# A two-layer AdaLN transformer with routed experts on one core: other orders for layer 0's batchwise routing and layer 1's head, leading parts sent first

## The chip, the core and the metric

The kernel runs on one core of a Trainium2 chip. The core has a matrix engine (TensorE; PE for its matmuls, PEld for its weight loads), VectorE (DVE), ScalarE (ACT), GpSimd (POOL) and SyncE (SP), each with a queue of its own that is worked off in order, and 16 DMA engines that all queues share. Engines wait for one another by semaphores only. The metric is the device time of one execution in microseconds; the output must be the reference's.

## The reference, cut

Two layers on x of 2 batches x 512 tokens x 256 columns. Each layer: a modulation vector from a small condition, a normalised and modulated attention with 16 heads of 16 columns under a causal mask, and a mixture of experts to which each token is routed (layer 0: 8 experts, 2 per token; layer 1: 16 experts, 4 per token).

```python
mod = (_silu(L0_c) @ L0_wmod).reshape(2, 6, 1, -1)        # sa, ca, ga, sb, cb, gb
h = _layernorm(x) * (1 + ca) + sa
x = x + ga * attention0(h)                                # softmax(q k / 4) v, then Wo
h = _layernorm(x) * (1 + cb) + sb
scores = h @ gate_w.T + gate_b + bias
top_scores, top_idx = jax.lax.top_k(scores, 2)
out = sum over the 2 experts of softmax(top_scores) * (silu(h @ w1.T + b1) @ w2.T + b2)
x = x + gb * out
... # layer 1 likewise: own modulation, biases in attention, an RMS norm, gated experts, top 4
```

## The kernel before, in words

One program per engine, written out by hand: each engine's block is Python that emits instructions in the order in which it runs, so the order of lines is the order of the queue. `l` is the layer, `b` the batch, `P` = 128, `TB` = 4 tiles of 128 tokens in a batch, `NG` = 8 groups of four heads (0 to 3 are batch 0).

**Queries and keys.** `fill(l, n)` is one of 12 projections (queries, keys and values by batch and half); ACT's `move_fill` writes each query or key result once as float32 and once as the leading bfloat16 part (part 0, semaphore `qkf_ready`), and DVE's `split_fill` works out parts 1 and 2 by three instructions (`parts_ready`). `spread_unit` (line 460) then copies six parts per side, 128 KB each, from `parts` to `big`, where four heads can be read side by side: SP sends the query side of units 0 and 1, POOL the key side of 0 and 1 and both sides of units 2 and 3. Of the six copies three are of part 0, two of part 1 and one of part 2 (`QSIDE`, `KSIDE`). They are all sent once `parts_ready` says that the split is done. One unit is two groups of heads.

**Attention.** Scores by query (line 1613) give row maxima (DVE, line 1115), which are split, turned (1651), moved (`move_maxima`, 1128) and sent by SP as two more rows of the query side (`send_maxima`, line 495, 4 KB each, `big<-mT`). Scores by key of a group (1633) wait for those rows; ACT takes the exponents (818), PE weighs the values (1663) and turns the context (1675).

**Routing of layer 0, batch by batch.** After the loop over groups PE runs, for batch 0: `weigh_values` of group 7, `turn_batch(0, 2, 0)` (1540) between its blocks, `gates` (1751), `turn_context`, `ranks` (1759 to 1766), `turn_batch(0, 1, 1)`, `project(0, 1)` (1555, batch 1's attention output), `places` (1778). DVE's `choose`, `slots_of_batch`, `mark_places` and `table_of_batch` stand between them. The table (`tokens_ready`) lets POOL gather the token rows of the 30 expert tiles (`gather`, 686; batch 0 has tiles 0 to 14, `PART` = 15). Ahead of its first gather POOL also waits for `zeroed`: five zero writes by SP (`zero_sums`), two of them of 1152 KB into `sums`.

**Steps of layer 0's mixture.** The 30 tiles go through PE in 33 steps, each with a turn (1816), a hidden matmul (1834), a second turn (1843) and an output matmul (1855) of four successive tiles. DVE copies the two turned results of each step (1416, 1424), ACT the activation (876) and the output (897), SP stores each output tile (574). POOL's `gather(i)` waits until PE has turned tile i-4. Between the steps stand: batch 1's turn, gates, ranks and places; layer 1's modulation (`modulation_columns`, 1512, and `modulation_rows`, 1523, on a table that SP loads at line 567); POOL's `gather_result` (618) for batch 0's 8 result gathers, which DVE's `combine` (1004 to 1014), `statistics` and `normalise` turn into layer 1's input of batch 0; and the first four fills of layer 1.

**Layer 1's head.** After the last step SP and POOL spread unit 0, POOL gathers batch 1's 8 results, DVE combines them between the row maxima of groups 0 and 1, and `normalise(1, 0, 1)` lets PE turn batch 1 and run fills 6 to 11.

## Time and profile before

| | us |
|---|---|
| median of 3 timed runs (651.01 to 653.05) | 651.03 |
| the profiled execution | 652.26 |
| its span, first to last instruction | 650.4 |
| PE busy (3222 matmuls) | 522.7 (80%) |
| DVE busy (860 instructions) | 365.9 (56%) |
| POOL busy (240 instructions) | 236.7 (36%) |
| mean granted TensorE clock | 0.894 of 2.4 GHz |

By stage of the span: layer 0's attention to about 144 us, routing and its mixture to 273, layer 1's head to 336, its attention and routing to 463, its mixture to the end. Idle time of PE is what to look for: PE carries 60% of the chain of work that ended last, DVE 14%, DMA 13%. A busy share over the whole span hides that PE stands still for long stretches in a few places, and that its clock is granted at half for some time around each of these. How to read the rows: a row of the timeline has the start, the duration, the engine and line, and in brackets how long the engine stood idle before it and who ended that.

### The profile page before, as it was taken

To read this page: it belongs to the slowest core of one execution; us is meant where nothing else is said; L and a number is where in the kernel's file an instruction comes from. 1 tells how busy PE (TensorE), PEld (TensorE's weight loads), DVE (VectorE), ACT (ScalarE), POOL (GpSimd) and SP (SyncE) were. 2 spreads that over 40 slices of the span, in tenths; PEclk is the share of its full clock that TensorE was granted. 3 is DMA by queue.
4 is the path that set the end of the run, shared out by engine and by line. 5 is a ranking of instruction groups with operands and counts; after the bars stand their busy time and mean duration, and the time that the engine had idled before them with its cause. 6 is when DMAs were issued, how large, how long until landed. Compare 5 with 4: busy or idle time off the path is not lost.

```text
span 650.4 us, 9921 instructions
## 1 busy us (share of the span) xinstructions
PE 522.7 (80%) x3222; PEld 346.1 (53%) x3222; DVE 365.9 (56%) x860; ACT 247.1 (38%) x546; POOL 236.7 (36%) x240
## 2 busy tenths in 40 slices
PE   4888879988699976933979888744699999999960
PEld 3454546556577855612545454544556666666630
DVE  4538777645563545446666853579754444444425
ACT  1415546652132311500346557422334444444430
POOL 2213031010532452142201610050357777777640
PEclk9979889996699987965989989975799999999995
DMA  8787162094422341395253633271124444444435
GB/s 289 90 98 97 18 133 27 28 367 176 121 91 66 108 129 50 77 167 120 39 61 51 179 132 134 106 305 47 41 56 83 82 75 80 77 79 80 66 51 192
DMA packets 36627, 69.32 MB, mean 107 GB/s; under 512 B 7140, under 2 KB 29108, under 8 KB 35688
## 3 DMA queue, kind: packets, MB, share of 16 engines
q0 software_dynamic: 14832, 32.00, 26.7%
q1 hardware_dynamic: 21464, 36.69, 18.5%
q8 instruction: 29, 0.48, 0.3%
q14 instruction: 14, 0.11, 0.1%
q10 hardware_dynamic: 288, 0.05, 0.0%
HBM read 39.84 MB, written 16.01 MB: 86 GB/s over the span
## 4 chain that ended last, share of the span: by engine, by line
PE 60%; DVE 14%; DMA 13%; issue 5%; POOL 4%; ACT 3%; SPq 1%; POOLq 0%; DVEq 0%; ACTq 0%
PE bank L1834 15%; PE bank L1855 9%; PE bank L1663 5%; PE bank L1633 4%; DMA big<-mT 4%; PE bank L1613 4%; DVE mx L1115 3%; PE bank L1555 3%; PE bank L1816 3%; PE bank L1843 2%; DMA big<-parts 2%; POOL ptm L618 2%; PE bank L1778 2%; PE bank L1831 2%; DMA ptm<-token_rows,token 2%
## 5 line engine op out<-in xcount | busy, mean ns | idle before, releaser
L1115 DVE TENSOR_REDUCE mx<-bank 128x4 f32<-128x512 f32 (+2 forms) x96 | 97.9, 1040 | 43.6 <-PE bank L1616 43.1
L1834 PE MATMUL bank<-big,ptm 128*128 x308 | 116.6, 502 | 0.0
L818 ACT ACTIVATE ptm<-bank 128x512 f32<-128x512 f32 x160 | 92.7, 597 | 62.2 <-PE bank L1636 59.6
L686 POOL DMA_INDIRECT ptm<-token_rows,token x77 | 77.0, 1000 | 97.8 <-DVE token L1344 47.3
L1613 PE MATMUL bank<-big 96*128 96x128 bf16 (+3 forms) x256 | 66.6, 326 | 29.7 <-DMA big<-parts 15.0
L460 POOL DMA_DIRECT2D big<-parts x72 | 38.6, 544 | 131.1 <-DVE parts L1036 78.1
L696 POOL DMA_INDIRECT sums<-ptm,token x47 | 74.2, 1579 | 31.4 <-ACT ptm L897 28.8
L1855 PE MATMUL bank<-big,ptm 128*128 (+1 forms) x308 | 80.4, 383 | 0.4 <-DVE ptm L1424 0.4
L1633 PE MATMUL bank<-big 98*128 98x128 bf16 (+3 forms) x256 | 68.3, 311 | 14.0 <-DMA big<-mT 9.9
L1834 PEld LDWEIGHTS bank<-big,ptm 128*128 128x128 f32 x308 | 56.0, 198 | 26.0 <-issue 23.5
L1436 DVE TENSOR_SCALAR tok<-bank 128x256 f32<-128x256 f32 x47 | 20.0, 425 | 78.0 <-PE bank L1834 58.3
L1855 PEld LDWEIGHTS bank<-big,ptm 128*128 128x128 f32 (+1 forms) x308 | 53.3, 193 | 6.6 <-issue 1.0
L1616 PE MATMUL bank<-constb 128*128 128x128 bf16 x256 | 54.4, 238 | 0.0
L1613 PEld LDWEIGHTS bank<-big 96*128 96x128 bf16 x256 | 27.4, 107 | 47.9 <-issue 37.4
L880 ACT ACTIVATE ctxden<-tok 128x256 f32<-128x256 f32 x47 | 19.6, 417 | 86.7 <-DVE tok L1436 86.7
L1633 PEld LDWEIGHTS bank<-big 98*128 98x128 bf16 x256 | 25.6, 100 | 45.9 <-ACT ptm L818 18.0
L1816 PE MATMUL bank<-consts,ptm 128*128 128x128 f32 x154 | 31.6, 289 | 22.0 <-DMA ptm<-token_rows,token 21.1
L1636 PE MATMUL bank<-constb 128*128 128x128 bf16 x256 | 49.1, 225 | 0.0
L614 POOL TENSOR_TENSOR rstd<-vareps,neghalf 128x4 f32<-128x4 f32 x8 | 8.5, 1065 | 103.2 <-DVE vareps L982 103.2
L1663 PE MATMUL bank<-ptm,big 128*32 128x128 f32 (+3 forms) x512 | 42.6, 450 | 1.5 <-issue 1.5
L1816 PEld LDWEIGHTS bank<-consts,ptm 128*128 128x128 f32 x154 | 21.6, 149 | 32.5 <-DMA ptm<-token_rows,token 13.6
L1843 PEld LDWEIGHTS bank<-consts,ptm 128*128 128x128 f32 (+1 forms) x154 | 20.8, 136 | 27.3 <-issue 24.5
(178 smaller groups left out, 847.1 us busy)
## 6 DMA issues: line engine op xcount, KB each, us to landing
big<-parts POOLq DMA_DIRECT2D x72, 128.0 KB, 5.4
big<-in_moe_dram SPq DMA_DIRECT2D x1, 6144.0 KB, 19.3
big<-in_moe_dram POOLq DMA_DIRECT2D x1, 4096.0 KB, 15.5
results<-ptm SPq DMA_DIRECT2D x30, 128.0 KB, 1.7
big<-in_moe_dram SPq DMA_DIRECT2D x1, 3456.0 KB, 17.6
big<-parts SPq DMA_DIRECT2D x24, 128.0 KB, 6.3
sums<-zeros SPq DMA_DIRECT2D x2, 1152.0 KB, 7.8
modbc<-modulation_rows SPq DMA_DIRECT2D x2, 1024.0 KB, 4.6
```

What stands on the lines that cost most here:

```text
L686: nc.gpsimd.indirect_dma_start(out=xt[:, i % 4, :], out_offset=None, in_=(halves[i // PART] if l == 0 else tokens_dram)[:, :], in_offset=b ...
L696: nc.gpsimd.indirect_dma_start(out=acc[i % 2][:, :], out_offset=bass.IndirectOffsetOnAxis(ap=token[:, i:i + 1], axis=0), in_=yt[:, i % 4, ...
L818: nc.scalar.activation(dst, src, ACT.Exp).then_inc(b_exp[l], 1)
L1115: nc.vector.tensor_reduce(mx[:, g % 2, :].rearrange("p (j i) -> p j i", j=HG)[:, j0:j0 + n, i], a_view(c), AX.X, ALU.max).then_inc(a_max[l ...
L1613: nc.tensor.matmul(dst[:, j, :], qr[u][0:SROWS, hl, i * P:(i + 1) * P], kr[u][0:SROWS, hl, 0:w], start=True, stop=False)
L1616: last = nc.tensor.matmul(dst[:, j, w - P:w], ident_b, causal_b, start=False, stop=True)
L1633: nc.tensor.matmul(ps[4 + c % 2][:, col:col + S - k * P], kr[u][0:MROWS, hl, k * P:(k + 1) * P], qr[u][0:MROWS, hl, k * P:S], start=True, ...
L1636: last = nc.tensor.matmul(ps[4 + c % 2][:, col:col + P], causal_b, ident_b, start=False, stop=True)
L1663: last = nc.tensor.matmul(ps[6][32 * j:32 * j + 32, k * P:S], vaug[:, b * TB + k, hg * HG + j, :], pt[:, g % 2, j, PK[k]:PK[k] + S - k * P ...
L1816: last = nc.tensor.transpose(stage_bank(l, 0, off)[:, k * P:(k + 1) * P], xt[:, r, k * P:(k + 1) * P], ident)
L1834: last = nc.tensor.matmul(dst, xtT[:, off % 2, k, :], moe_w1(l, k, e), start=False, stop=(k == KD - 1))
L1855: last = nc.tensor.matmul(dst, hidT[0:HK[l], off % 2, k, :], moe_w2(l, k, e), start=False, stop=(k == 1))
```

## The change

Orders only; no arithmetic is added or taken away.

- `spread_unit`: the three copies of part 0 are sent after `qkf_ready`, the other three after `parts_ready`, on both layers.
- SP: the 2.3 MB of zero writes (`zero_sums(1)`) go behind the loads of layer 1's modulation table and projection weights; the modulation rows are stored at tile 8, not 16; unit 0's query side of layer 1 is sent at tile 26 of the result stores, not after them.
- Batch 0's turn and its ACT copy move into the last group's loop; then PE runs gates, `weigh_values`, ranks, `turn_context`, `modulation_columns(1)`, `places`, the turn, and `project(0, 1)` last. DVE takes `modulation_columns(1)` and `table_of_batch(0)` ahead of `residual(1)`. PE's `modulation_rows(1)` moves from step 12 to step 0, DVE's from 14 to 2; batch 1's routing moves one or two steps forward.
- POOL gathers results 4 to 7 one tile earlier (23, not 24) and takes `inverse_root(1, 0, 0)` one tile later (28, not 27); DVE's `combine`, `statistics`, `normalise` of layer 1's batch 0 move one or two steps forward, PE's turn from step 28 to 26 and the fills from steps 29 to 32 to steps 27, 28, 30 and 31.
- Layer 1's head: DVE takes all maxima of group 0 ahead of `combine`, and two of group 1 ahead of `normalise`; PE turns the maxima ahead of batch 1.

The diff, cut to its lines and what stands beside them:

```diff
--- before.py
+++ after.py
@@ -374,7 +374,7 @@
 
-columns_bank = [ps[7], ps[0]]
+columns_bank = [ps[7], ps[2]]
 rows_bank = [[ps[6], ps[7]], [ps[2], ps[1]]]
@@ -426,6 +426,7 @@
 SIDES_FIRST = 4
+FILL_STEPS = [12, 13, 15, 16]
 
@@ -455,8 +456,10 @@
         dst, side = ((qr, QSIDE), (kr, KSIDE))[n]
-        eng.wait_ge(parts_ready[l], 2 * u + n + 1)
-        for r in range(TERMS):
+        eng.wait_ge(qkf_ready[l], 2 * u + n + 1)
+        for r in sorted(range(TERMS), key=lambda r: side[r]):
+            if side[r] == 1 and side.index(1) == r:
+                eng.wait_ge(parts_ready[l], 2 * u + n + 1)
             issue.dma_start(dst[u][r * HD:(r + 1) * HD, :, :],
@@ -520,7 +523,8 @@
     for l in range(2):
-        spread_unit(sp, nc.sync, l, 0, (0,), spread[0])
+        if l == 0:
+            spread_unit(sp, nc.sync, 0, 0, (0,), spread[0])
         spread_unit(sp, nc.sync, l, 1, (0,), spread[1])
@@ -559,21 +563,23 @@
             zero_sums(0)
-            zero_sums(1)
             nc.sync.dma_start(big[:, 0:spare], dram["moe0"]).then_inc(ld_w_lo[0], 16)
...
             nc.sync.dma_start(wqkv[:, :, :], dram["wqkv"][1]).then_inc(ld_wqkv[1], 16)
+            zero_sums(1)
             store_rows(1)
...
                 nc.sync.dma_start(results[i // PART][i % PART * P:(i % PART + 1) * P, :], yt[:, i % 4, :]).then_inc(y_kept[i % 4], 16)
-                if i == PART + 1:
+                if i == 8:
                     keep_rows(1)
+                if i == SLOTS_T[0] - 4:
+                    spread_unit(sp, nc.sync, 1, 0, (0,), spread[0])
             continue
@@ -711,10 +717,10 @@
                         pool.wait_ge(y_kept[r], 16 * len(range(r, PART, 4)))
-                if i in (PART + 7, PART + 9):
-                    for n in range((i - PART - 7) * 2, (i - PART - 7) * 2 + 4):
+                if i in (PART + 7, PART + 8):
+                    for n in range((i - PART - 7) * 4, (i - PART - 7) * 4 + 4):
                         gather_result(n)
-                if i == PART + 12:
+                if i == PART + 13:
                     inverse_root(1, 0, 0)
@@ -824,10 +830,10 @@
                     move_transposed(0, 1, [0])
+                if l == 0 and p == NG - 1 and c == 7:
+                    move_transposed(0, 2, [0])
             if l == 1 and p == NG - 2:
                 move_transposed(1, 1, [0])
-        if l == 0:
-            move_transposed(0, 2, [0])
         move_context(NG - 1)
@@ -911,18 +917,18 @@
                 act_step(0, s)
-                if s == 3:
+                if s == 0:
+                    move_modulation(1)
+                if s == 2:
                     move_transposed(0, 2, [1])
-                if s == 7:
+                if s == 6:
                     exponents_of_gates()
-                if s == 13:
-                    move_modulation(1)
-                if s == PART + 13:
+                if s == PART + 11:
                     move_transposed(1, 0, [0])
...
                     act.wait_ge(rows_kept, 32)
-                if s >= PART + 14:
-                    move_fill(1, s - PART - 14)
+                if s - PART in FILL_STEPS:
+                    move_fill(1, FILL_STEPS.index(s - PART))
             continue
@@ -1154,25 +1160,24 @@
         else:
+            for c in range(NA):
+                maxima(0, c)
+            split_maxima(0)
             combine(0, 2)
-            maxima(0, 0)
-            maxima(0, 1)
+            move_maxima(0)
             combine(0, 3)
             statistics(1, 0, 1)
-            for c in range(2, NA):
-                maxima(0, c)
-            split_maxima(0)
+            maxima(1, 0)
+            maxima(1, 1)
             normalise(1, 0, 1, measured=True)
             split_fill(1, 6)
-            move_maxima(0)
-            maxima(1, 0)
+            maxima(1, 2)
             split_fill(1, 7)
-            maxima(1, 1)
             split_fill(1, 8)
-            maxima(1, 2)
-            split_fill(1, 9)
         for c in range(3, NA):
             maxima(1, c)
+            if (l, c) == (1, 3):
+                split_fill(1, 9)
         split_maxima(1)
@@ -1367,13 +1372,14 @@
             choose(0)
-            context(NG - 1)
             slots_of_batch(0)
...
             mark_places(0)
+            context(NG - 1)
             tiles_of_experts(PART)
+            modulation_columns(1)
+            table_of_batch(0)
             residual(1)
-            table_of_batch(0)
             statistics(0, 1, 1)
@@ -1461,33 +1467,32 @@
                     second_norm(1)
-                if s == 5:
+                if s == 2:
+                    modulation_rows(1)
+                if s == 4:
                     choose(1)
                     gates_in()
+                if s == 6:
+                    slots_of_batch(1)
                 if s == 7:
-                    slots_of_batch(1)
-                if s == 8:
                     mark_places(1)
                     tiles_of_experts(PART)
+                if s == 8:
+                    gates_out()
                 if s == 9:
-                    gates_out()
+                    table_of_batch(1)
                 if s == 11:
-                    table_of_batch(1)
-                if s == 12:
-                    modulation_columns(1)
                     link(nc.vector.tensor_scalar(qkb4[:, 0:2], qkb[:, 0:2], HD ** -0.5, None, ALU.mult))
                     nc.vector.tensor_copy(qkb4[:, 2:4], qkb[:, 2:4]).then_inc(qkb_done, 1)
-                if s == 14:
-                    modulation_rows(1)
-                if s == PART + 7:
+                if s == PART + 6:
                     combine(0, 0)
-                if s == PART + 10:
+                if s == PART + 8:
                     combine(0, 1)
                     statistics(1, 0, 0)
-                if s == PART + 12:
+                if s == PART + 10:
                     normalise(1, 0, 0, measured=True)
-                if s >= PART + 14:
-                    split_fill(1, s - PART - 14)
+                if s - PART - 1 in FILL_STEPS:
+                    split_fill(1, FILL_STEPS.index(s - PART - 1))
             continue
@@ -1701,16 +1706,17 @@
             pe.wait_ge(hT_sb[0], SLOTS_T[0])
-            turn_batch(1, 0, 1, xhat_ready[1], TB)
-            fill(1, 6)
             turn_maxima(0)
...
             scores_by_query(1, 1)
+            pe.wait_ge(mT_ready[1], 1)
+            turn_batch(1, 0, 1, xhat_ready[1], TB)
+            fill(1, 6)
+            scores_by_query(1, 2)
             fill(1, 7)
+            scores_by_query(1, 3)
             fill(1, 8)
-            scores_by_query(1, 2)
             fill(1, 9)
-            scores_by_query(1, 3)
             fill(1, 10)
@@ -1738,6 +1744,8 @@
                     project(0, 0)
+                if (l, p, c) == (0, NG - 1, 6):
+                    turn_batch(0, 2, 0, tok_ready[0], 1)
                 if c == 7 and p >= 1:
@@ -1783,15 +1791,15 @@
         if l == 0:
-            weigh_values(NG - 1, (0,))
-            turn_batch(0, 2, 0, tok_ready[0], 1)
-            weigh_values(NG - 1, (1, 2, 3))
             gates(0)
+            weigh_values(NG - 1, range(TB))
+            ranks(batch_tiles[0], rank_room(0), count_room(0))
             turn_context(NG - 1)
-            ranks(batch_tiles[0], rank_room(0), count_room(0))
+            modulation_columns(1)
+            places(batch_tiles[0], table_room(0))
             turn_batch(0, 1, 1, ctx_ready[0], NG // B)
+            pe.wait_ge(mod_sb[1], 1)
             project(0, 1)
-            places(batch_tiles[0], table_room(0))
         else:
@@ -1878,26 +1886,24 @@
                 continue
+            if s == 0:
+                pe.wait_ge(wo_read[0], NT // 2)
+                modulation_rows(1)
+            if s == 2:
+                pe.wait_ge(rows_read, 4)
+                turn_batch(0, 2, 1, tok_ready[0], 1)
             if s == 3:
-                turn_batch(0, 2, 1, tok_ready[0], 1)
-            if s == 4:
                 gates(1)
-            if s == 6:
+            if s == 5:
                 ranks(batch_tiles[1], rank_room(1), count_room(1))
-            if s == 9:
-                modulation_columns(1)
-            if s == 10:
+            if s == 8:
                 places(batch_tiles[1], table_room(1))
-            if s == 12:
-                modulation_rows(1)
-            if s == PART + 13:
-                pe.wait_ge(mod_sb[1], 1)
-                pe.wait_ge(rows_read, 4)
+            if s == PART + 11:
                 turn_batch(1, 0, 0, xhat_ready[1], TB)
-            if s == PART + 14:
+            if s == PART + 12:
                 pe.wait_ge(ld_wqkv[1], 16)
-            if s >= PART + 14:
-                fill(1, s - PART - 14)
+            if s - PART in FILL_STEPS:
+                fill(1, FILL_STEPS.index(s - PART))
 
```

## Rows read from the trace of the kernel before

**Rows 1.** Windows: length, busy us by engine, granted clock, DMA share, GB/s.
```profile
21.80:33.60 11.80, 8.79 (x29) 4.14 (x27) 4.30 (x7) 4.43 (x8) 3.64 (x6) 1.00 1.06 133
...
54.20:66.40 12.20, 10.75 (x81) 6.12 (x80) 11.26 (x16) 7.64 (x13) 5.46 (x11) 1.00 0.99 130
...
321.40:333.20 11.80, 9.76 (x77) 5.50 (x75) 10.96 (x15) 9.11 (x15) 5.22 (x11) 1.00 1.00 135
```

**Rows 2.** Chain that ended last, 0 to 100 us: start, duration, what.
```profile
25.66 9.74 DMA big<-parts
...
62.11 6.16 DMA big<-mT
```

**Rows 3.** Timeline of single engines, 0 to 72 us.
```profile
17.88 0.59 ACT L786 ACTIVATE parts<-bank 128x512 bf16<-128x512 f32 x1
...
20.49 19.50 SPq L460 DMA_DIRECT2D big<-parts  x12
```

**Rows 4.** Chain that ended last, 120 to 170 us.
```profile
130.25 3.51 PE bank L1555 x16
...
147.69 1.90 PE bank L1751 x16
...
155.29 6.54 PE bank L1555 x16
```

**Rows 5.** PE's timeline, 168 to 262 us.
```profile
168.18 0.66 PE L1816 MATMUL bank<-consts,ptm 128*128 128x128 f32 x2 [4.66 <-DMA ptm<-token_rows,token]
...
194.94 1.85 PE L1512 MATMUL bank<-silc,big 128*128 128x2 f32 x16
...
204.89 3.59 PE L1523 MATMUL bank<-big,silc 128*2 128x512 f32 x8
...
252.88 0.69 PE L1816 MATMUL bank<-consts,ptm 128*128 128x128 f32 x2 [6.40 <-DMA ptm<-token_rows,token]
...
257.01 0.38 PE L1816 MATMUL bank<-consts,ptm 128*128 128x128 f32 x2
...
259.14 1.04 PE L1540 MATMUL bank<-consts,tok 128*128 128x128 f32 x8
```

**Rows 6.** DMA issues, 125 to 200 us: KB each, median us to landing.
```profile
sums<-zeros SPq DMA_DIRECT2D x2, 1152.0 KB, 7.8
big<-in_wmod_dram SPq DMA_DIRECT2D x1, 1536.0 KB, 8.2
```

**Rows 7.** Instructions on layer 1's modulation table: duration, first and last start.
```profile
L567 SPq DMA_DIRECT2D big<-in_wmod_dram x1: 503/503/503, 145.6 to 145.6; - x1
```

**Rows 8.** POOL's timeline, 222 to 254 us.
```profile
229.71 0.95 POOL L686 DMA_INDIRECT ptm<-token_rows,token  x1 [0.30 <-issue]
...
234.71 1.06 POOL L618 DMA_INDIRECT ptm<-results,slot_u  x1 [0.30 <-issue]
...
248.87 1.05 POOL L614 TENSOR_TENSOR rstd<-vareps,neghalf 128x4 f32<-128x4 f32 x1 [8.89 <-DVE vareps L982]
```

**Rows 9.** Chain that ended last, 208 to 345 us.
```profile
236.08 3.21 DMA ptm<-token_rows,token
...
244.40 0.89 DVE ptm L1007 x2
...
273.03 1.67 DMA results<-ptm
274.70 3.37 issue
...
286.91 6.61 DMA ptm<-results,slot_u
...
298.41 0.17 DVE vareps L982
...
303.63 1.30 DVE tok L990 x4
...
328.03 8.20 DMA big<-mT
```

## The prediction

> **What bounds the kernel now.** I read the granted clock and the windows first, then the chain of work that ended last, then each engine's timeline where PE stands still. PE carries most of the chain, so the reader is to look for the places where PE waits, and for the half clock (1.2 GHz instead of 2.4 GHz) around them. Five lie in the part that the change touches.
> (1) The spreads of query and key parts. While twelve copies of 128 KB run, the DMA share is about 1.0 and the rate 130 to 135 GB/s for some 12 us [rows 1]; PE waits for the last of them at 35.4 [rows 2].
> (2) The 4 KB transfer of the maxima's rows takes 6.16 us in layer 0 and 8.20 us in layer 1 when it falls into such a burst [rows 2, 9], and lands 2 to 3 us after the burst's end at 66.4 and 333.2 [rows 1].
> (3) The entry to layer 0's mixture: `project(0, 1)` takes 6.54 us at half clock, against 3.51 us for the same 16 matmuls of batch 0 at full clock [rows 4]; then PE stands still 4.66 us for the first gather [rows 5].
> (4) A step of the mixture that waits 6.40 us for a gather [rows 5], because POOL stands 8.89 us in `inverse_root` ahead of it [rows 8].
> (5) Layer 1's head: from the last store of a result at 273.03 to `normalise` at 303.63 PE only does scores between waits [rows 9].
>
> **The change, part by part.** The working is against the profiled execution of 652.26 us (span 650.4 us and 1.9 us around it); the median of the runs shown is 651.03 us, 1.2 us less, and the same gains are taken off it. Everything behind layer 1's head is untouched and only shifts.
>
> A, first spread of layer 0. ACT ends the leading part at 17.88 + 0.59 = 18.47; SP sends the first copy at 20.49 [rows 3]. So three of six copies can go 2.0 us earlier, and the three others (SP and POOL each need about 0.6 us to issue one: 3.64 us of POOL for six [rows 1]) follow before the engines run dry. Since the burst is bound by the DMA engines (share 1.06 for 11.8 us [rows 1]), its end moves with its start: gain 1.9 us. Below: 0, if the last landing hangs on the last issue alone. Above: PE's stall shrinks, and if the clock then stays up, work behind it runs at full clock; the two projections show 3.0 us for a stretch of that kind (6.54 against 3.51 [rows 4]), so 4.9. I take 1.9.
>
> B, units 2 and 3 of layer 0. The same lead of two microseconds and a little more (ACT's result is there while DVE still does maxima) brings the burst's end from 66.4 to about 64, and the maxima's transfer lands at about 65.9 instead of 62.11 + 6.16 = 68.27. The chain runs through that transfer [rows 2], so PE gains most of these 2.4 us, 2.2 by my count, until DVE's maxima are next late; a stretch at half clock behind the wait goes with it, of which I count 1.1 us, a third of the 3.0 above. I take 3.3 us. Bounds 0 and 4.
>
> The Trainium skill ("DMA: Bandwidth & Descriptors", Queues, rings and completion order) says that a DMA engine goes round robin between the queue rows that it has work for, packet by packet. By it SP's 4 KB would not wait for POOL's whole burst, and an earlier end of the burst would bring nothing; the rows above, 6.16 and 8.20 us, speak against it here.
>
> C, entry to the mixture. Batch 0's turn (1.0 us) goes beside the exponents of group 7; ACT's copies delay the last exponents by 1.1 us, so I count nothing for it. `places` and the table no longer stand behind `project(0, 1)`; the projection now covers the first gather's latency: gain 4.6 us, the idle time [rows 5]. `modulation_columns` (1.85 us) and `modulation_rows` (3.59 us) leave the steps [rows 5]: 5.4 us. Where they go: the columns to a place where PE waits for DVE's `mark_places`; the rows to step 0, behind `residual(1)`, beside DVE's statistics, without which step 1 can't start. About 2.0 of the 3.6 us are hidden there, 1.6 us are paid. DVE's own `modulation_rows` holds the copies of a step at either place: 0.
> New waits: the columns need the table load, issued at 145.6 [rows 7] and landing 8.2 us later [rows 6], at 153.8, or a little sooner without the zero writes before it. The gates, which started at 147.69 [rows 4], start 3.0 us sooner without the turn and the two us of values and copies ahead of them; behind them stand 1.9 us of gates, 2.5 of values, 0.5 of ranks and 0.6 of the context's turn, so PE is at the columns at about 150.5, and DVE's chain from gates to `mark_places` (some 9.5 us) is through at about 154.2. With the columns at 153.3 and half clock behind that wait (3.4 us, twice the full-clock time), `places` is about 2.0 us late (bounds 0 and 3). Behind PE's wait stand `places` and the turn; DVE's `table_of_batch` stands behind its own `modulation_columns`. The zero writes are now last in SP's row behind store, table and weights, and POOL's first gather waits for all of them. I estimate them landed at 160 to 162, from the 7.8 us that such a write took to its landing beside another load, set behind the table's 153.8 [rows 6]; tokens are ready at 157 to 161, so at most 1 to 3 us, and the projection covers that. C: 4.6 + 5.4 - 1.6 - 2.0 = 6.4; I take 6.0 for a gather or two that is late behind `inverse_root(0, 1, 1)`. Bounds 0.5 (nothing covered, rows at half clock) and 9.
>
> D, second half of the mixture. The wait of 6.40 us goes, for `inverse_root` now stands one gather later and its variance comes two steps sooner; so do 2.0 us of half clock (257.01 - 252.88 = 4.13 for that step, 259.14 - 257.01 = 2.13 for the next [rows 5]). Against that: gather 23 now stands behind all four result gathers, so it is issued at about 234.7 instead of 229.71 [rows 8], lands 3.2 us later [rows 9], and PE waits 1.7 us more. DVE's second `combine` with its statistics (244.4 to 248.87 [rows 8, 9], 5 us with its start) now stands at step 23, ahead of tile 24's copy: I work out 3.2 us of PE's wait, and 2.0 us of half clock after it. The splits, moved off the last steps, give back about 1.2 us of short waits there. D: 8.4 - 6.9 + 1.2 = 2.7. Bounds 0 and 6.4.
>
> E, layer 1's head. Before, from the last store (273.03) the chain is 1.67 us to landing, 3.37 us that no row explains, eight gathers (278.06 to 287.9), the last landing 6.61 us after its issue began at 286.91, 5.1 us of combine and statistics to 298.6, and then 5.0 us in which DVE does maxima before it normalises at 303.63 [rows 9]. After: unit 0 is spread during the last steps, so its burst is nearly over when the gathers run (landing 5.4 us), POOL's key copies no longer stand ahead of the gathers (0.7 us instead of 3.37), and the maxima stand before or beside. New: SP's last store queues behind its own query copies (4 us instead of 1.67), and POOL's root (1.0 us) and the rest of two maxima come in front of `normalise` (2 us). E: 1.2 + 2.7 + 5.0 - 2.3 - 1.9 = 4.7. Bounds 1 (the unexplained 3.37 us stay and the landing stays) and 8.
>
> F, units 2 and 3 of layer 1: as B, the 8.20 us transfer lands about 2.4 us earlier; half clock stays. Bounds 0 and 4.
>
> Sum: 1.9 + 3.3 + 6.0 + 2.7 + 4.7 + 2.4 = 21.0 us. Profiled execution: 652.26 - 21.0 = 631.3; median: 651.03 - 21.0 = 630.0 us. All lower bounds together leave 1.5 us of gain, all upper ones 36 us.
>
> **The rivals.**
> The burst does not move the maxima's transfer: what holds it is a latency of its own, as the rule above would have it. Then B and F fall away: 630.0 + 5.7 = 635.7. For it: the transfer lands 2 to 3 us after the burst, not at its end. Against: it does so both times.
> The new waits in the mixture eat its gain: gather 23 and the combine ahead of tile 24 cost a full half-clock step each (D is -3 instead of 2.7), and what the head gains is halved by PE's clock, which is low there either way (E 2.3): 630.0 + 5.7 + 2.4 = 638.1. For it: a wait before step 22, for the first four result gathers, is kept as it is, and the two new ones follow it within two steps.
> Slower than before: POOL's first gather waits for the zero writes. They now stand behind store, table and weights. If they ran no faster than the spreads (133 GB/s [rows 1]), 2.3 MB would take 17.7 us from 153.8 and land at 172, 10 us behind my forecast, and the time would be 640; it becomes slower than before only if they land more than 21 us late, after some 182 us, which is a rate below 80 GB/s: then 655 us. Against it: the same writes landed 7.8 us (median) after their issue, beside another load [rows 6].
> No change: the stalls move and nothing is won, 651.0. For it: POOL and DVE are shared by steps, gathers and head. Against: the waits (1), (3) and (4) have one named cause each, and each is taken away.
>
> **How the numbers follow.** Forecast 0.65 (with the case of a clock that stays up in A, 625 to 627, in it), transfer not moved 0.12, waits in the mixture 0.13, no change 0.05, slower 0.05. The two middle cases are faster too. A measurement of this kernel can tell about 0.3% (2 us) from no change. Faster 0.90, same 0.05, slower 0.05. The range reaches down to 619, half way to all upper bounds, and up to 642, past the second rival and the zero writes at the spreads' rate.
>
> **What the profile after would show.** A: first scores at about 33.6, not 35.5, the burst's DMA share beginning near 20. B, F: transfers of the maxima of 3 to 5 us, PE's wait before group 1's scores by key gone in layer 0. C: the projection ending before or just when step 0's tile lands, no wait of 4.66 us, step 15 some 6 us earlier relative to the end of attention; wrong if PE waits over 3 us for the table load or POOL's first gather for the zero writes. D: no wait of 6.40 us, waits before steps 23 and 25 instead. E: the results' last gather landing within 21 us of the last store, PE's turn of batch 1 at about 285. The prediction is wrong by most if the gathers of results still land 6 us late behind the spread's second burst.

## The result and the profile after

The changed kernel takes 636.3 us (median; 632.6 to 637.4), the kernel before, beside it, 651.2: a ratio of 0.975, with a 95% interval of 0.972 to 0.979. The forecast was 630.0 in a range of 619 to 642: the direction and the range held, but of 21.0 us that were forecast some 15 came. The profiled execution of the changed kernel is the fastest of its runs (632.6 us, span 630.5, mean granted clock 0.907 against 0.894), so some of what it shows is more than a usual run gives. Two executions were slow as a whole and stand in no ratio: one of the changed kernel (642.1 us) and the profiled one of `table_early` (640.1 us), which is missing from the table below for this reason.

The chain of waits after (start, length, what), its transfers only. They answer to [rows 2] and [rows 9]:

```profile
24.25 9.89 DMA big<-parts
...
59.64 5.54 DMA big<-mT
...
78.88 5.53 DMA modulation_rows<-big
...
85.40 4.34 DMA big<-mT
...
263.57 7.46 DMA results<-ptm
...
313.62 7.33 DMA big<-mT
```

The first spread and the transfers of maxima come sooner, but two things are longer: the row of gates (8 KB, `modulation_rows<-big`) takes 5.53 us, where it took 4.17, and the last store of a result lands 7.46 us after its issue. In the kernel before this store landed after 4.3 us, and not after the 1.67 us of [rows 9]; first the chain's row of before, then that store among the DMA issues of before from 272 to 279 us:

```profile
83.54 4.17 DMA modulation_rows<-big
...
results<-ptm SPq DMA_DIRECT2D x1, 128.0 KB, 4.3
```

It landed at 277.31, and POOL's first gather followed 0.75 us later at 278.06, as it follows the landing by 0.75 us in the changed kernel (271.03, then 271.78). So the 3.37 us for which [rows 9] names nobody were the rest of this landing, beside the query and key copies of unit 0.

PE's timeline after, from the entry to layer 1's head (start, busy, line, operation, in brackets the idle time before it and what ended it), answers to [rows 4, 5]:

```profile
150.58 2.85 PE L1517 MATMUL bank<-silc,big 128*128 128x2 f32 x16 [2.15 <-DMA big<-in_wmod_dram]
153.29 3.57 PE L1786 MATMUL bank<-parts,ptm 128*128 128x16 f32 x16
156.71 1.95 PE L1545 MATMUL bank<-consts,tok 128*128 128x128 f32 x8
159.57 6.40 PE L1560 MATMUL bank<-wo,feat 128*128 128x256 f32 x16 [0.92 <-ACT feat L759]
165.81 0.38 PE L1824 MATMUL bank<-consts,ptm 128*128 128x128 f32 x2
166.76 3.60 PE L1528 MATMUL bank<-big,silc 128*2 128x512 f32 x8 [0.56 <-DVE x L1074]
...
173.22 0.25 PE L1839 MATMUL bank<-ptm,ones_b 96*128 x1 [1.48 <-ACT ptm L882]
...
225.06 0.44 PE L1824 MATMUL bank<-consts,ptm 128*128 128x128 f32 x2 [2.80 <-DMA ptm<-token_rows,token]
230.95 0.69 PE L1824 MATMUL bank<-consts,ptm 128*128 128x128 f32 x2 [1.74 <-DMA ptm<-token_rows,token]
239.62 0.41 PE L1824 MATMUL bank<-consts,ptm 128*128 128x128 f32 x2 [1.25 <-DVE ptm L1422]
...
270.64 0.22 PE L1618 MATMUL bank<-big 96*128 96x128 bf16 x1 [4.24 <-DMA big<-parts]
292.05 1.94 PE L1545 MATMUL bank<-consts,tok 128*128 128x128 f32 x8 [10.11 <-issue]
```

The wait of 4.66 us for the first gather and the one of 6.40 us in the mixture are gone. In their place stand 2.15 us for the modulation's table, four groups at half clock behind it (columns, places, turn, and the projection with 6.40 us), and 1.48 us behind ACT, which loads its table there.

To see where gains come and go, each span is cut at six places that all kernels have: DVE's copy of the maxima of groups 3 and 7 of layer 0 (`mT`), the end of the mixture's last output on ACT, PE's turn of batch 1 ("to turn"), and the copies for groups 1 and 7 of layer 1 ("l. 1"). Us of each stretch, from one profiled execution of each kernel:

| kernel | to group 3 | to group 7 | to last output | to turn | to l. 1 group 1 | to l. 1 group 7 | rest | span |
|---|---|---|---|---|---|---|---|---|
| before | 84.0 | 41.9 | 147.0 | 32.2 | 22.1 | 67.8 | 255.3 | 650.4 |
| after | 79.4 | 43.6 | 140.6 | 28.5 | 20.8 | 62.8 | 254.9 | 630.5 |
| lead_only | 80.1 | 45.0 | 147.4 | 33.3 | 21.9 | 62.5 | 255.7 | 645.8 |
| lead_undone | 81.6 | 42.1 | 140.8 | 29.9 | 21.6 | 65.8 | 259.1 | 640.9 |
| lead_not_unit3 | 79.3 | 40.3 | 141.1 | 28.6 | 20.7 | 64.2 | 255.7 | 629.9 |
| silu_first | 82.2 | 44.6 | 143.1 | 28.4 | 21.9 | 63.8 | 254.6 | 638.6 |
| zeros_early | 79.6 | 44.9 | 141.6 | 28.4 | 20.8 | 63.3 | 256.3 | 635.0 |
| both_early | 79.9 | 43.8 | 138.3 | 28.7 | 22.2 | 65.4 | 256.1 | 634.3 |
| spread_after_stores | 79.6 | 45.1 | 143.3 | 30.0 | 21.0 | 63.3 | 256.4 | 638.8 |
| tail_undone | 78.8 | 43.8 | 143.6 | 29.6 | 21.9 | 63.9 | 256.3 | 638.0 |
| turn_first | 81.8 | 44.9 | 135.4 | 28.3 | 20.8 | 62.6 | 257.2 | 630.9 |
| turn_first_best | 79.1 | 41.9 | 135.5 | 25.0 | 20.6 | 63.2 | 255.8 | 621.3 |
| rows_in_wait | 79.2 | 41.9 | 136.3 | 24.8 | 21.9 | 65.2 | 256.3 | 625.5 |

Stretches with the same code differ by 1 to 3 us from run to run (the rest, untouched by all, by 4.5); so a term is read from several kernels, not from one pair.

### The profile page after: what moved, and what is told of

It is laid out like the page before. It is cut to its first block, busy times and chain, and to the rows that moved or that the text cites. A ratio compares the mean times of both kernels' runs of the same rounds, so it can differ in the third digit from the quotient of the medians.

```text
span 630.5 us, 9921 instructions
## 1 busy us (share of the span) xinstructions
PE 518.2 (82%) x3222; PEld 345.5 (55%) x3222; DVE 367.5 (58%) x860; ACT 247.1 (39%) x546; POOL 236.6 (38%) x240
## 3 DMA queue, kind: packets, MB, share of 16 engines
q0 software_dynamic: 14832, 32.00, 28.5%
## 4 chain that ended last, share of the span: by engine, by line
PE 63%; DMA 14%; DVE 12%; issue 5%; ACT 3%; POOL 3%; SPq 1%; POOLq 0%; ACTq 0%; DVEq 0%
PE bank L1842 15%; PE bank L1863 9%; PE bank L1668 5%; PE bank L1638 4%; DMA big<-mT 4%; PE bank L1618 4%; PE bank L1560 3%; DVE mx L1121 3%; PE bank L1582 3%; PE bank L1786 2%; PE bank L1824 2%; PE bank L1851 2%; PE bank L1839 2%; POOL ptm L624 2%; PE bank L1576 2%
## 5 line engine op out<-in xcount | busy, mean ns | idle before, releaser
L1842 PE MATMUL bank<-big,ptm 128*128 x308 | 114.9, 496 | 0.0
L702 POOL DMA_INDIRECT sums<-ptm,token x47 | 74.2, 1579 | 30.9 <-ACT ptm L903 28.7
L1638 PE MATMUL bank<-big 98*128 98x128 bf16 (+3 forms) x256 | 66.8, 305 | 14.0 <-DMA big<-mT 9.6
L1618 PE MATMUL bank<-big 96*128 96x128 bf16 (+3 forms) x256 | 64.4, 318 | 12.7 <-DMA big<-parts 7.5
L1621 PE MATMUL bank<-constb 128*128 128x128 bf16 x256 | 52.6, 232 | 0.0
L1641 PE MATMUL bank<-constb 128*128 128x128 bf16 x256 | 48.3, 222 | 0.0
L1851 PEld LDWEIGHTS bank<-consts,ptm 128*128 128x128 f32 (+1 forms) x154 | 20.7, 135 | 26.8 <-issue 24.1
L1824 PEld LDWEIGHTS bank<-consts,ptm 128*128 128x128 f32 x154 | 21.3, 145 | 23.4 <-issue 10.1
```

The source lines that it names most:

```text
L702: nc.gpsimd.indirect_dma_start(out=acc[i % 2][:, :], out_offset=bass.IndirectOffsetOnAxis(ap=token[:, i:i + 1], axis=0), in_=yt[:, i % 4, ...
L1618: nc.tensor.matmul(dst[:, j, :], qr[u][0:SROWS, hl, i * P:(i + 1) * P], kr[u][0:SROWS, hl, 0:w], start=True, stop=False)
L1621: last = nc.tensor.matmul(dst[:, j, w - P:w], ident_b, causal_b, start=False, stop=True)
L1638: nc.tensor.matmul(ps[4 + c % 2][:, col:col + S - k * P], kr[u][0:MROWS, hl, k * P:(k + 1) * P], qr[u][0:MROWS, hl, k * P:S], start=True, ...
L1641: last = nc.tensor.matmul(ps[4 + c % 2][:, col:col + P], causal_b, ident_b, start=False, stop=True)
L1824: last = nc.tensor.transpose(stage_bank(l, 0, off)[:, k * P:(k + 1) * P], xt[:, r, k * P:(k + 1) * P], ident)
```

## The experiments

Medians and ratios are each against runs of the kernel before on the same chip (649.8 to 652.8 us).

**Leading parts alone** (`lead_only`): the kernel before with the new `spread_unit`, and nothing else.

```
-                eng.wait_ge(parts_ready[l], 2 * u + n + 1)
-                for r in range(TERMS):
+                eng.wait_ge(qkf_ready[l], 2 * u + n + 1)
+                for r in sorted(range(TERMS), key=lambda r: side[r]):
+                    if side[r] == 1 and side.index(1) == r:
+                        eng.wait_ge(parts_ready[l], 2 * u + n + 1)
```

> The kernel before with one part of the change: leading parts are sent first, in every spread; all orders else are the old ones. Theory: terms A, B and F come from this part alone, and so does the gain behind 336 us of the profiled run, which no term foresaw. Then the rows of layer 0's second half of attention start 3.0 us sooner than before, layer 1's first scores by key another 2.2, and layer 1's unit 3 gives up to 4.6 more: 651.2 - 9.8 = 641.4 us. Rival 1: what came behind 336 belongs to the other orders, since its stalls depend on where the head ends: 651.2 - 5.2 = 646. Rival 2: the terms A and B are given back by the mixture's gathers, which stand still for other reasons: 649.

Measured: 647.9 us, ratio 0.992 (0.990 to 0.994), a gain of 5.1 us. **Leading parts undone** (`lead_undone`): the changed kernel with these lines the other way round.

> The changed kernel with all parts sent in the old order. Theory: 636.3 + 9.8 = 646.1 us, with PE's first scores back at about 35.5 and the first scores by key at about 68. Rival 1 (the gain behind 336 belongs to the other orders): 641.5. Rival 2: under 639, since the new entry and the new head hide what the spread costs.

Measured: 640.5 us, ratio 0.982 (0.980 to 0.984): without the leading parts the change still gains 11.8 us of its 16. The two agree: this part is worth 4 to 5 us and the other orders 11 to 12, so the theory's 9.8 is refuted, and rival 1's price is near in both. Its reason is not: in `lead_only` the gain lies just where rival 1 denies it, behind group 1 of layer 1 (62.5 us against 67.8), and what is missing is the gain of A and B, 0.8 us by group 7 of layer 0. The table shows where it stayed: to group 3 the leading parts bring some 3 us (79.9 on average of 11 kernels, 82.8 of two without; the ranges, 78.8 to 82.2 and 81.6 to 84.0, touch), from group 3 to group 7 they cost as much.

**Unit 3 in the old order** (`lead_not_unit3`):

```
                lead = u < 3          # unit 3: as before the change
                eng.wait_ge((qkf_ready if lead else parts_ready)[l], 2 * u + n + 1)
                for r in sorted(range(TERMS), key=lambda r: side[r]) if lead else range(TERMS):
```

> The changed kernel with unit 3 alone sent in the old order (both layers). Theory: in layer 0, B's gain of 4.7 us at the maxima's read of group 2 was cut to 3.0 because the leading parts of unit 3's keys now stand ahead of the transfers of the gates' rows; with unit 3 as before these transfers take 4.2 us instead of 5.5, so attention's second half begins 1.0 to 1.6 us sooner; in layer 1 the stalls of 1.8 and 1.8 us for unit 3 come back with their half clock, up to 4.6 us. Sum: 636.3 - 1.3 + 4.6 = 639.6. Rival: unit 3's order decides nothing in layer 1, and only layer 0's part is seen: 635.

Measured: 633.8 us, ratio 0.974 (0.971 to 0.976). POOL's rows (start, busy, line, operation; in brackets its idle time) and the chain in the changed kernel, then in this one:

```profile
75.09 4.93 POOL L463 DMA_DIRECT2D big<-parts  x9 [19.08 <-PE bank L1641]
89.69 1.57 POOL L463 DMA_DIRECT2D big<-parts  x3 [9.67 <-DVE parts L1042]
```

```profile
75.05 3.26 POOL L464 DMA_DIRECT2D big<-parts  x6 [18.64 <-PE bank L1642]
89.66 3.13 POOL L464 DMA_DIRECT2D big<-parts  x6 [11.35 <-DVE parts L1043]
```

```profile
78.85 4.16 DMA modulation_rows<-big
83.99 3.98 DMA big<-mT
```

With the change nine copies instead of six run beside the 8 KB row of gates, because the keys' three leading copies wait for ACT alone and no longer for DVE; the row takes 5.53 us (5.96 in `lead_only`) instead of 4.16, and on SP the maxima of group 3 stand behind it. From group 3 to group 7, eight kernels with the leading parts in unit 3 of layer 0 need 43.6 to 45.1 us, five without them 40.3 to 42.1: a cost of 2.8 us, twice what was expected. The row's own delay is 1.4 us of it; where the rest arises is not shown. In layer 1, where no row of gates stands there, the stretch to group 7 is 62.5 to 65.4 us (ten kernels) with the leading parts in unit 3 and 64.2 to 67.8 (three) without: by the means they bring about 2 us there. This is not shown by this run alone: two of the three kernels without have no leading parts at all, and its own 64.2 lies among those with them. By these means the two cancel, and the median is not distinguishable from the changed kernel's.

**ACT's copy behind the first Silu** (`silu_first`):

```
-                        if s == 0:
+                        if s == 1:
                             move_modulation(1)
```

> The changed kernel with ACT's copy of the gates' rows one step later, behind the first Silu, so that the load of Silu's table (1.28 us) no longer stands behind that copy. Theory: PE's wait of 1.48 us before the transpose of step 2 goes, and the mixture is 1.3 us sooner: 635.0. Rival: PE is then held at the same place by DVE, which does the second normalisation at that time: 636.3, with the wait put down to DVE.

Measured: 639.9 us, ratio 0.979 (0.977 to 0.981), no gain over the change (0.975, up to 0.979); the wait of 1.48 us is gone, and two stand for it:

```profile
176.93 0.25 PE L1839 MATMUL bank<-ptm,ones_b 96*128 x1 [0.32 <-ACT ptm L882]
...
180.02 0.25 PE L1839 MATMUL bank<-ptm,ones_b 96*128 x1 [0.80 <-issue]
```

From the start of the rows to the gates of batch 1 it is 10.4 us instead of 10.9: 0.4 won, nearly the rival. That the second wait has no named cause stays so; DVE is busy with the second norm and the gates' rows there.

**The table early** (`table_early`): its load moves ahead of the bias rows and the store.

```
+                    sp.wait_ge(wo_ps[0], NT // 4)
+                    nc.sync.dma_start(wmods[1], dram["wmod"][1]).then_inc(ld_mod[1], 16)
                     lay_bias_rows()
                     store_rows(0)
-                    (the same two lines)
```

> The changed kernel with the table of the modulation (1.5 MB) loaded as soon as its room is free, ahead of the bias rows and the store of the tokens, at about 131 instead of 142.6 us. Theory: term C fell short by the wait for this table (2.15 to 3.5 us before the columns) and by the half clock that follows it through columns, places, turn and projection. Without it PE is at the places when DVE has marked them, 1.7 us sooner, and at full clock these four take some 8 us instead of 15; the first tile is then held by its gather, 4 to 5 us sooner than now: 636.3 - 4.5 = 631.8. Rival 1: PE stands still there for DVE anyway, the clock falls all the same, and only 1.7 us are won: 634.6. Rival 2: the loads collide elsewhere (the weights of the mixture are in flight until 135): 636.

Measured: 633.1 us, ratio 0.974 (0.970 to 0.977), between the theory's 631.8 and rival 1's 634.6. From its profile only the entry is read:

```profile
150.34 1.84 PE L1517 MATMUL bank<-silc,big 128*128 128x2 f32 x16
154.08 3.59 PE L1786 MATMUL bank<-parts,ptm 128*128 128x16 f32 x16 [1.90 <-DVE ptm L1318]
...
160.35 6.49 PE L1560 MATMUL bank<-wo,feat 128*128 128x256 f32 x16 [0.89 <-ACT feat L759]
```

The columns run at once and at full clock (1.84 us), but then PE waits 1.90 us for DVE's marks, and places and projection are at half clock as before: the mechanism of rival 1. **Zero writes early** (`zeros_early`: `zero_sums(1)` right behind `zero_sums(0)`) and **both** (`both_early`):

> The changed kernel with the zero writes of layer 1 (1.3 MB) back at their old place, ahead of the weights of the mixture. Theory: POOL's first gather is then issued at about 158.5 instead of 160.4 but was covered by the projection, which ends at 166: no change, 636.3, with PE's wait for the modulation's table as it was. Rival 1: the first tile hangs on the zero writes, and is 2 us sooner: 634.3. Rival 2: the table lands later behind the zero writes and the weights: 638.

> Both: the table early and the zero writes at their old place. Theory: with the table early the projection no longer covers the first gather, and then the zero writes decide by about a microsecond: 630.8, one less than the table alone. Rival 1 (half clock stays, so that the projection covers all): the same as the table alone. Rival 2: table, weights and zero writes together are too much for the time before the gates, and the table is waited for again: 636.

Measured: 636.7 us, ratio 0.981 (0.977 to 0.985, overlapping the change's), and 633.8, 0.976 (0.971 to 0.981). The zero writes are 2.3 MB, not the 1.3 of the first expectation. POOL's first gather in the changed kernel, then with the zero writes early, with PE's wait for the table there:

```profile
160.35 1.11 POOL L692 DMA_INDIRECT ptm<-token_rows,token  x1 [20.46 <-DMA sums<-zeros]
```

```profile
161.02 1.11 POOL L692 DMA_INDIRECT ptm<-token_rows,token  x1 [19.57 <-DVE token L1349]
...
152.42 3.58 PE L1517 MATMUL bank<-silc,big 128*128 128x2 f32 x16 [3.66 <-DMA big<-in_wmod_dram]
```

The gather then hangs on DVE's tokens and no longer on the zero writes, and the first tile still comes behind the projection: the zero writes were hidden, as the theory said. The table lands 27.8 us behind group 7's maxima here, as in the other kernels that load it at this place (27.4 to 28.2), so rival 2 of `zeros_early` falls. In `both_early` it lands 26.2 us behind them, 18.3 to 18.5 where it is early and the zero writes are not ahead of it, and PE waits 2.04 us for it again: the mechanism of that run's rival 2.

**Query copies behind the last store** (`spread_after_stores`): 

```
-                if l == 0:
-                    spread_unit(sp, nc.sync, 0, 0, (0,), spread[0])
+                spread_unit(sp, nc.sync, l, 0, (0,), spread[0])
...
-                        if i == SLOTS_T[0] - 4:
-                            spread_unit(sp, nc.sync, 1, 0, (0,), spread[0])
```

> The changed kernel with layer 1's first query copies sent behind the last store of a result, as before the change. Theory: the last store's landing falls back from 7.46 us to about 1.7, so the results' last four gathers run some 5 us sooner; but query and key copies then start together behind the stores, beside these gathers, whose last landing takes over 6 us again, and the first scores are 4 us later: over all 1 to 2 us slower, 637.8. Rival: the early copies cost the stores more than they bring, and without them it is 3 us faster: 633.3.

Measured: 639.4 us, ratio 0.983 (0.979 to 0.987). POOL's first gather of a result and PE's first scores and turn, in the changed kernel and here:

```profile
271.78 1.00 POOL L624 DMA_INDIRECT ptm<-results,slot_u  x1 [13.16 <-DMA results<-ptm]
```

```profile
270.49 1.01 POOL L621 DMA_INDIRECT ptm<-results,slot_u  x1 [7.37 <-DMA results<-ptm]
...
278.08 0.26 PE L1615 MATMUL bank<-big 96*128 96x128 bf16 x1 [7.20 <-DMA big<-parts]
298.07 1.94 PE L1542 MATMUL bank<-consts,tok 128*128 128x128 f32 x8 [8.57 <-issue]
```

The last output ends at 268.03 here and at 263.54 in the changed kernel, so the first gather is 2.5 us behind it instead of 8.2. But the scores come 10.1 us behind it instead of 7.1, the maxima hold DVE, and the turn is 30.0 instead of 28.5 us behind: the theory. Its 1.5 us are only a part of the loss, some 5 us by the ratios (0.983 against 0.975); the others lie ahead of the last store and are not explained.

**The mixture's second half undone** (`tail_undone`): gathers, combines, root, turn and fills at their old steps; on POOL:

```
-                        if i in (PART + 7, PART + 8):
-                            for n in range((i - PART - 7) * 4, (i - PART - 7) * 4 + 4):
+                        if i in (PART + 7, PART + 9):
+                            for n in range((i - PART - 7) * 2, (i - PART - 7) * 2 + 4):
...
-                        if i == PART + 13:
+                        if i == PART + 12:
                             inverse_root(1, 0, 0)
```

> The changed kernel with the second half of layer 0's mixture in the old order: gathers of results ahead of gathers 23 and 25, combines, root, turn, fills and splits at their old steps. Theory: term D is undone, 4.0 us by the traces from step 15 to the last output, and the fills come two steps later, so that the query copies of layer 1 start behind the last stores and the head loses 2 us more: 636.3 + 6 = 642.3, and a wait of some 6 us for a gather stands again near the end of the mixture. Rival 1: D is worth what was forecast, 2.7, and the head nothing: 639. Rival 2: the order of the gathers is worth nothing in this kernel: 636.

Measured: 643.2 us, ratio 0.989 (0.986 to 0.993): by the ratios some 9 us above the changed kernel, more than the theory's 6. The old wait for POOL's root is back, and with it PE's of 6.47 us:

```profile
242.14 1.05 POOL L620 TENSOR_TENSOR rstd<-vareps,neghalf 128x4 f32<-128x4 f32 x1 [9.14 <-DVE vareps L988]
...
246.21 0.69 PE L1824 MATMUL bank<-consts,ptm 128*128 128x128 f32 x2 [6.47 <-DMA ptm<-token_rows,token]
```

By the table it loses about 2 us up to the last output (143.6 against a mean of 141.7 for six kernels with the same entry order) and one in the head; the rest of the loss lies in no single stretch. The profiled execution (640.3 us) is 2.9 us faster than the median, so the table understates the loss.

**The turn first** (`turn_first`): the table early, zero writes ahead of `wqkv`, and this order (calls only, cut):

```
 dve:   choose(0); context(NG - 1); slots_of_batch(0); mark_places(0); ...
 pe:    ranks; turn_context(NG - 1); turn_batch(0, 1, 1, ...); modulation_columns(1); places; project(0, 1)
```

> The changed kernel with the table of the modulation loaded early, the zero writes ahead of layer 1's query weights, and the entry in another order: DVE divides the last context before it lays the slots, PE turns it before the columns and the places. Theory: in the changed kernel, and with the table early too, PE stands still about 2 us for one thing ahead of the places, and the clock falls to half behind that. Here the wait is cut into two of some 0.9 us; if the clock stays up, the first tile is turned some 15 us after DVE's first logits instead of 22.2, and the time is 636.3 - 7 = 629.3. Rival 1: the clock falls behind the shorter waits as well; then places, turn and projection at half clock give 18 to 19 us: 632.8. Rival 2: the later marks cost what is won: 636.

**All that looked good** (`turn_first_best`): this with layer 0's unit 3 in the old order, ACT's copy at step 1, and the query copies two stores sooner (`SLOTS_T[0] - 6`).

> All that looked good so far in one kernel: the entry with the turn first, layer 0's unit 3 in the old order (layer 1's stays with leading parts first), ACT's copy of the gates' rows behind the first Silu, and layer 1's first query copies two stores sooner. Theory: 629.3 from the entry, less 2.5 for layer 0's unit 3, less 0.4 for the Silu, less 2 for the head: 624.4. Rival 1: the entry's clock falls: 628. Rival 2: the query copies, two stores sooner, hold up more of the last stores, ACT waits for their landing, and the head loses 2 us: 628.5 at full clock.

Measured: 632.4 us, ratio 0.971 (0.967 to 0.975), and **624.4 us, 0.960 (0.956 to 0.964)**, faster than both kernels. PE in the second one:

```profile
146.06 1.09 PE L1546 MATMUL bank<-consts,tok 128*128 128x128 f32 x8 [0.81 <-DVE tok L1144]
146.99 1.84 PE L1518 MATMUL bank<-silc,big 128*128 128x2 f32 x16
150.37 3.09 PE L1787 MATMUL bank<-parts,ptm 128*128 128x16 f32 x16 [1.53 <-DVE ptm L1319]
153.30 5.90 PE L1561 MATMUL bank<-wo,feat 128*128 128x256 f32 x16
```

The wait of 0.81 us cost no clock, the one of 1.53 did (rival 1 of `turn_first`, and its time, 632.8, was met). The combined kernel's time is that of its theory, 624.4, by luck and not by its sum: the entry gave 3 us less, the head 3.5 instead of 2 (25.0 to the turn instead of 28.5), and unit 3 some 3 instead of 2.5. There the last store lands in 3.31 us.

**The gates' rows in that wait** (`rows_in_wait`): `modulation_rows(1)` behind the columns, into `ps[4]` and `ps[5]`, ACT's copy ahead of the steps.

> The combined kernel with the gates' rows moved out of step 0 of the mixture into PE's last wait of 1.53 us ahead of the places (into two other banks, which the scores have left). Theory: the clock falls in the entry because PE stands still ahead of the places; with 1.85 us of rows there (3.6 at half clock) it does not, places and projection run at full clock (1.8 and 3.5 us instead of 3.1 and 5.9), and the rows' 3.6 us and a wait of 0.56 leave the steps. The first tile is then held by its gather alone, 1 to 2 us sooner than now, and all steps behind it another 4.1: 624.4 - 5.4 = 619. Rival 1: the clock falls all the same, the rows are paid for in the entry, and only 1 us is won: 623.4. Rival 2: what is won is given back at step 22, where PE waits for gathers that POOL issues at its own pace: 622.

Measured: 626.0 us, ratio 0.962 (0.957 to 0.967): no gain on the combined kernel. PE's timeline here, and then a row of the windows, of the combined kernel and of this one (stretch, its length, busy time of PE, PE's loads, DVE, ACT and POOL, then the granted clock, the DMA share and GB/s):

```profile
148.75 3.60 PE L1528 MATMUL bank<-big,silc 128*2 128x512 f32 x8
152.28 1.96 PE L1786 MATMUL bank<-parts,ptm 128*128 128x16 f32 x16
154.08 3.70 PE L1560 MATMUL bank<-wo,feat 128*128 128x256 f32 x16
158.86 0.41 PE L1826 MATMUL bank<-consts,ptm 128*128 128x128 f32 x2 [1.08 <-DMA ptm<-token_rows,token]
161.04 0.66 PE L1826 MATMUL bank<-consts,ptm 128*128 128x128 f32 x2 [1.77 <-DVE ptm L1422]
```

```profile
153.00:156.00 3.00, 3.00 (x10) 2.46 (x9) 1.23 (x7) 0.00 (x0) 0.96 (x1) 0.50 0.01 6
```

```profile
153.00:156.00 3.00, 3.00 (x21) 2.79 (x21) 1.23 (x7) 1.73 (x2) 0.18 (x1) 1.00 0.01 4
```

Without the idle time the clock stays at 1.00 (2.4 GHz), and places and projection take 1.96 and 3.70 us: this is what the half clock cost. But the rows take 3.60 us at full clock too (the 1.85 of the expectation was a wrong price), and the steps without them wait for the gather and for DVE instead, after which the clock falls there: the first tile comes 37.8 us behind group 7's maxima instead of 38.0, the last output 136.3 instead of 135.5. The theory's mechanism held, its gain did not; by step 4 (171.54 us here, 171.96 in the combined kernel) nearly all of it is given back. Rival 2 was right in kind; the place is the first steps, not step 22.

## Why the prediction was right, and where it was wrong

**A and B, first half right, second half lost.** Forecast 5.2 us together. To group 3 the changed kernel gained 4.7, and on average of the kernels about 3 came: the scores start 1.3 us sooner, and the transfer of maxima does follow POOL's burst. The burst's DMA share ends at about 63 and the transfer lands at 65.18, some 2 us behind, as at 66.4 and 68.27 before [rows 1, 2]. In all 14 traces this transfer lands 0.4 to 1.1 us behind the last of the twelve copies. So rival 1 failed by its mechanism, though its time, 635.7, is close to the one measured. The failed step is B's for unit 3: "The same lead" was counted as a gain for both units. It is one only where nothing small runs beside the copies; here it cost 2.8 us. On average A and B bring nothing by group 7 (124.6 us against 124.9); the profiled execution shows 3.0. The three kernels that lead in units 0 to 2 alone are at 120.6 there, so A and unit 2 are worth 4.3 of the 5.2 us. The Trainium skill ("DMA: Bandwidth & Descriptors", Queues, rings and completion order) has a DMA engine take packets from the queue rows in turn. For the row of gates the changed kernel's trace agrees: it lands at 84.41, ahead of the last of POOL's nine copies (86.85), only later than beside six; the transfer of maxima, behind all twelve copies, does not show it.

**C, the entry wrong, the steps right.** Forecast 6.0; C and D together gave 5.5 us of 8.7 (147.2 against 141.7 to the last output, means of the two kernels with the old orders there and of six with the new ones). The gather's latency was covered and the zero writes were hidden as forecast (first gather at 160.35, forecast 160 to 162 for their landing). The failed step is "`places` is about 2.0 us late". From group 7's maxima to the first tile's turn 2.6 us were to be won (4.6 - 2.0); it takes 42.8 us after (165.81 - 122.99) and 42.2 before (168.18 [rows 5] - 125.97), and on average 43.5 after and 41.7 before: 1.8 us were lost. The wait for the table came as said in the changed kernel (2.15 us; in four of the seven kernels with this entry it is 3.3 to 3.7, beyond the 3 us that the prediction set as its sign of being wrong), but columns, places, turn and projection all run at half clock behind it, of which the forecast had priced the columns: without the wait it is 40.4 us (`table_early`), with the wait cut in two 38.0. In the steps the 3.8 us (5.4 - 1.6) came, on average of the same kernels: step 15 begins 41.2 us behind the first tile instead of 45.0 (41.4 and 44.5 in the changed kernel and before). So C alone brought some 2.0 us. In the steps a wait of 1.48 us is left behind ACT's table load of 1.28 us, which before ran beside the projection (at 155.21) and now stands behind the rows; `silu_first` gives 0.4 of it back:

```profile
170.39 1.06 ACT L765 ACTIVATE parts<-bank 2x512 f32<-2x512 f32 x2 [11.10 <-PE bank L1528]
171.47 1.28 ACT L882 ACT_TABLE_LOAD   x1
```

**D, near, its size open.** Forecast 2.7. From step 15 to the last output it is 3.6 us on average of the same kernels (60.6 against 57.0) and 4.0 in the profiled execution; undone in `tail_undone`, it takes some 2 us there with it, and over all 9 us, most of which has no named place. The 6.40 us went, waits of 2.80, 1.74 and 1.25 came; POOL's root still stands 5.08 us but no longer on PE's path.

**E, the sum near, by two errors that cancel.** Forecast 4.7, measured 4.2 (32.7 against 28.5 us, six kernels within 0.4). With the same orders but without leading parts it is 29.9 (`lead_undone`), so up to 1.4 of it may be theirs. The failed step is "0.7 us instead of 3.37": those 3.37 us were no delay of POOL's but the landing of the last store, and the store behind the query copies took 7.46 us, not 4. From the last output to the first gather 3.2 us were lost (5.06, then 8.24), where 0.4 were to be won. What paid for it are the eight gathers, from the first issue to the last landing 11.5 us instead of 15.5 (4.0 instead of the 1.2 forecast), and 2.9 us from there to the turn (11.65, then 8.80; forecast 3.1). The turn stands at 292.05, not at about 285 as the prediction's sign had it, since A to D brought less. `spread_after_stores` shows that the copies are worth it all the same, and the combined kernel that two stores sooner they cost less.

**F, the sum near, at another place.** Forecast 2.4, all by one transfer. To the maxima of group 1 about 0.5 us came, and the transfer behind them became 7.33 us instead of 8.20 (7.1 to 7.9 in the others with leading parts, 8.35 in `lead_undone`), since its burst still stands ahead of it. From these maxima to group 7 it is 2.3 us on average and 5.0 in the profiled execution, 0.9 of the 5.0 by this transfer and the rest further on. So "Everything behind layer 1's head is untouched and only shifts" was wrong, and against F itself, which names unit 3.

**The rivals.** Rival 2, that the mixture's new waits eat its gain, is refuted by `tail_undone`; the slower one, zero writes before the first gather, by `zeros_early`. The sum of the stretches' means (about 0 + 5.5 + 4.2 + 0.5 + 2.3 = 12.5) leaves some 3 us of the measured 15 to 16 open, which is within what single executions of these stretches differ by.

## What to carry to other kernels

Sending the ready part of a transfer first helps only if nothing short runs beside it that others wait for: look at what the extra copies collide with, for each place that calls the helper, also in the layer that was not meant. A wait that replaces another of the same length ahead of a row of matmuls saves little, since they run at half clock behind either; price every group up to the next busy stretch, and check whether cutting the wait into shorter ones keeps the clock. When an order is changed, see which short things moved onto the path (here a table load). When the chain of waits ends a DMA early and names nobody behind it, ask for that DMA's landing: the wait may be the DMA's own.

## What the runs showed of the hardware

- PE's waits ahead of the entry: behind 0.81 us the granted clock stayed at 1.00, behind 1.53 us (`turn_first_best`), 1.90 (`table_early`) and 2.15 (the changed kernel) it went to 0.50 and stayed there for 6.8, 13.7 and 13.7 us although PE was nearly always busy; in attention a wait of 2.27 us (`lead_undone`) left the next matmul at full clock (0.39 us), one of 2.87 (`silu_first`) did not (0.61). So the length of the wait alone does not decide.
- Eight matmuls of 2 rows by 512 columns in f32 (`modulation_rows`) take 3.60 us at a granted clock of 1.00, as much as at its places in the kernel before (3.59) and in the changed one (3.60); 16 of 128 by 256 take 3.51 to 3.70 at full and 6.40 at half clock.
- A 128 KB store took 1.7 us with nothing beside it (the kernel before, the stores ahead of the last), 4.28 with six 128 KB copies of POOL's under way and SP's own behind it (before, the last store), 7.46 with six in its own queue ahead of it (the changed kernel) and 3.31 where these were sent two stores sooner (`turn_first_best`).
- A 4 KB transfer of maxima took 1.7 to 1.8 us with nothing beside it, 4.0 to 4.5 in layer 0 behind a load of 1024 KB that SP issues just ahead of it (`modbc<-modulation_rows`), 5.1 to 7.0 beside twelve copies of 128 KB in layer 0, 7.1 to 8.4 in layer 1.
